# Transposing the later tiles of h by DMA, with z on VectorE and the low half of h on GpSimd

## The diff under test

From tile 7 on, ScalarE writes the normalized rows twice: as f16 (`h_row`, two buffers) and as f32 (`h`). GpSimd subtracts the one from the other and writes the low half as f16. SyncE sends each half through a DMA that transposes it, straight into `hT_hi` and `hT_lo`; TensorE waits for both to have landed. The first norm of these tiles is made three jobs ahead instead of two, so job 4 makes two of them (tiles 6 and 7). From job 4 on z is made by VectorE from PSUM in one operation, where ScalarE had made a scaled copy `az` and GpSimd the product. Tiles 0 to 6 are transposed as before. TensorE's loop over jobs 8 to 13 is unrolled.

```diff
+BY_DMA = 7
+        h_row = sb("h_row", [P, 2 * 2 * D], F16)
         def z_on_pool(j):
-            return not isinstance(j, int) or 0 < j < TILES
+            return 0 < j < E
+        def first_in(j):
+            return [i for i in (j + 2, j + 3) if 2 < i < TILES and i - (3 if i >= BY_DMA else 2) == j]
...
+            for i in range(BY_DMA, TILES):                       # SyncE
+                sp.wait_ge(h_done, i + 1)
+                sp.dma_start_transpose(block_of(hT_hi, i).rearrange("p (k t) -> p k t", k=K), row_part(i, 0))\
+                    .then_inc(hT_landed[i], 16)
+                sp.wait_ge(h_lo_done, i - BY_DMA + 1)
+                sp.dma_start_transpose(block_of(hT_lo, i).rearrange("p (k t) -> p k t", k=K), row_part(i, 1))\
+                    .then_inc(hT_landed[i], 16)
...
             def job(j):                                          # GpSimd
                 if z_on_pool(j):
                     z_of(j)
-                if not isinstance(j, int) or j + 2 < TILES:
-                    rstd_first(j + 2)
+                for i in first_in(j - 1):
+                    h_low(i)
+                for i in first_in(j):
+                    rstd_first(i)
...
+            def h_low(i):
+                if i >= BY_DMA:
+                    pool.wait_ge(h_done, i + 1)
+                    if i - 2 >= BY_DMA:
+                        pool.wait_ge(hT_landed[i - 2], 32)
+                    pool.tensor_tensor(row_part(i, 1), h[:, :], row_part(i, 0), ALU.subtract).then_inc(h_lo_done, 1)
...
             def up(j, tile, expert):                             # TensorE
-                if loading:
+                if j < BY_DMA:
                     pe.wait_ge(hT_hi_done, j + 1)
+                elif j < TILES:
+                    pe.wait_ge(hT_landed[j], 32)
...
-                if not isinstance(j, int) or j + 1 < TILES:
+                if j + 1 < BY_DMA:
                     transpose_h(j + 1)
...
-            with pe.Fori(WF_ONES + 1, TILES - 2, 2) as j:
-                job(j)
-                job(j + 1)
-            for j in range(TILES - 2, JOBS):
+            for j in range(WF_ONES + 1, JOBS):
                 job(j)
...
             def norm_first(i):                                   # ScalarE
                 act.wait_ge(nmr1_done, i + 1)
-                if not isinstance(i, int) or i > 0:
+                if i >= BY_DMA:
+                    if i - 2 >= BY_DMA:
+                        act.wait_ge(hT_landed[i - 2], 32)
+                    act.activation(row_part(i, 0), block_of(x1, i), ACT.Identity, bias=nmr1[:, :], scale=rstd1[:, :])
+                if i > BY_DMA:
+                    act.wait_ge(h_lo_done, i - BY_DMA)
+                elif i > 0:
                     act.wait_ge(hT_done, i)
                 act.activation(h[:, :], block_of(x1, i), ACT.Identity, bias=nmr1[:, :], scale=rstd1[:, :])\
                     .then_inc(h_done, 1)
...
-                if not fixed or j + 1 < TILES:
+                if j + 1 < BY_DMA:
                     hT_high(j + 1)
...
-                if not fixed or j + 2 < TILES:
-                    norm_first(j + 2)
+                for i in [2] if j == 0 else first_in(j):
+                    norm_first(i)
...
-                if not fixed or j + 1 < TILES:                   # VectorE
+                if j + 1 < BY_DMA:
                     hT_low(j + 1)
...
+                for i in new[1:]:
+                    stats_first(i)
+                    var_first(i)
+                    shift_first(i)
```

More of the change, by code:

```diff
@@ L202, in gated_experts_kernel @@
         bn2_done, mv2_done, var2_done, rstd2_done = sem("bn2_done"), sem("mv2_done"), sem("var2_done"), sem("rstd2_done")
-        h_done, hT_done = sem("h_done"), sem("hT_done")
+        h_done, hT_done, h_lo_done = sem("h_done"), sem("hT_done"), sem("h_lo_done")
+        hT_landed = {i: sem(f"hT_landed{i}") for i in range(BY_DMA, TILES)}
         hT_hi_done, hT_lo_done = sem("hT_hi_done"), sem("hT_lo_done")
@@ L241, in w_block, with row_part @@
             return t[:, bass.ds(e * (K * D) + k * D, D)]
+        def row_part(i, n):
+            at = (2 * (i % 2) + n) * D
+            return h_row[:, at:at + D]
+        def first_in(j):
+            return [i for i in (j + 2, j + 3) if 2 < i < TILES and i - (3 if i >= BY_DMA else 2) == j]
         WF_MAX, WF_ONES, WF_SCALED, WF_GRID, WF_ROUNDED = 5, 7, 8, 9, 10
@@ L357, in job @@
                     z_of(j)
-                if not isinstance(j, int) or j + 2 < TILES:
-                    rstd_first(j + 2)
-                if not isinstance(j, int) or E <= j:
+                for i in first_in(j - 1):
+                    h_low(i)
+                for i in first_in(j):
+                    rstd_first(i)
+                if E <= j:
                     rstd_second(j - E)
@@ L445, in up @@
             def up(j, tile, expert):
-                loading = not isinstance(j, int) or j < TILES
-                if loading:
+                if j < BY_DMA:
                     pe.wait_ge(hT_hi_done, j + 1)
+                elif j < TILES:
+                    pe.wait_ge(hT_landed[j], 32)
                 def lo_ready():
-                    if loading:
+                    if j < BY_DMA:
                         pe.wait_ge(hT_lo_done, j + 1)
@@ L914, in job @@
                 fixed = isinstance(j, int)
-                if not fixed or 0 < j < TILES - 2:
-                    stats_first(j + 2)
+                new = first_in(j)
+                if new:
+                    stats_first(new[0])
                 if fixed and j == TILES + E:
@@ L921, in job @@
                     shift_second(j - E - 1)
-                if not fixed or 0 < j < TILES - 2:
-                    var_first(j + 2)
+                if new:
+                    var_first(new[0])
                 if fixed and j < JOBS and not z_on_pool(j):
@@ L943, in job @@
                     add_y(j - 1)
-                if not fixed or E - 1 <= j < TILES - 2:
-                    shift_first(j + 2)
+                if E - 1 <= j and new:
+                    shift_first(new[0])
                 if not fixed or E <= j < TILES + E:
```

## The program it belongs to

```python
x = x + tanh(g_xattn[0]) * experts(layernorm(x), token_ids, ctx, ctx, ctx)   # (4, 512, 512) f32
x = x + tanh(g_ffn[0]) * ffn(layernorm(x), weight)

def experts(h, token_ids, Wg, Wu, Wd):          # E = 4 experts, all weights ctx[e], 512 x 512
    expert = minimum(clip(token_ids, 0, 24999) // 6250, 3)
    for e in range(4):
        a = h @ Wg[e].T                         # Wu is the same matrix: u = a
        y = (silu(a) * a) @ Wd[e].T
        out = where(expert == e, y, out)

def ffn(x, weight):                             # both operands quantized to fp8 e4m3 by their
    ...                                         # global maximum, product rounded to bf16
```

## Where the time went without the edit

| | |
|---|---|
| time, median of 3 runs | 205.53 us (205.48 to 206.47) |
| profiled execution: its own time, its span | 204.08 us, 202.2 us |
| busy in the span: PE, DVE, ACT, POOL | 147.7, 154.5, 116.7, 86.5 us |
| first up product of the jobs after the fourth to the last down product | about 53 to 150 us |
| mean granted TensorE clock | 0.947 of full |

### Profiler output for the unedited kernel

How to read it: one execution, slowest core, us unless ns; L and a number is a source line. 1 busy time by engine, 2 the same in 40 slices (tenths; PEclk the granted TensorE clock), 3 DMA queues, 4 the chain that set the end, 5 groups by cost and what they waited for, 6 DMA issues and landing times.

```text
span 202.2 us, 3155 instructions
## 1 busy us (share of the span) xinstructions
PE 147.7 (73%) x759; PEld 73.7 (36%) x764; DVE 154.5 (76%) x348; ACT 116.7 (58%) x178; POOL 86.5 (43%) x120
## 2 busy tenths in 40 slices
PE   0232949798999999999989999999951285566700
PEld 0101425243555455555544454455420133233200
DVE  2886799879746999987988876556687899998720
ACT  2455596887455755688956562433222987666510
POOL 7167888230334323444467854211111014556670
PEclk9999999999999999999999999999996559999975
DMA  2837998200000000000000000000000002132341
GB/s 49 333 96 199 355 406 269 64 2 0 3 0 0 2 3 0 0 3 0 2 0 0 0 0 0 5 0 0 2 0 0 3 0 83 72 156 104 157 194 66
DMA packets 5646, 13.28 MB, mean 66 GB/s; under 512 B 1024, under 2 KB 1536, under 8 KB 5632
## 3 DMA queue, kind: packets, MB, share of 16 engines
q0 software_dynamic: 2560, 8.39, 11.4%
q1 hardware_dynamic: 2784, 4.73, 6.7%
q10 hardware_dynamic: 288, 0.00, 0.1%
HBM read 8.92 MB, written 4.19 MB: 65 GB/s over the span
## 4 chain that ended last, share of the span: by engine, by line
PE 36%; DVE 29%; ACT 12%; issue 11%; POOL 8%; DMA 1%; DVEq 1%; POOLq 0%
PE four_ps L437 9%; PE four_ps L429 9%; PE four_ps L442 9%; DVE w_hi L1007 3%; PE four_ps L469 3%; DVE hT_hi L1015 3%; POOL z L353 3%; POOL x L322 3%; PE four_ps L543 2%; DVE x L1019 2%; DVE w_lo L792 2%; ACT sg L592 2%; ACT y L671 2%; ACT w L583 2%; DVE bn L800 2%
## 5 line engine op out<-in xcount | busy, mean ns | idle before, releaser
L345 POOL DMA_INDIRECT out<-x,token_of x16 | 19.3, 1208 | 25.4 <-DVE x L1019 23.0
L353 POOL TENSOR_TENSOR z<-az,sg 128x512 f32<-128x512 f32 x15 | 19.0, 1267 | 25.6 <-ACT az L594 17.2
L340 POOL TENSOR_TENSOR rstd<-var,minus_half 128x1 f32<-128x1 f32 x16 | 8.8, 549 | 47.7 <-DVE var L856 47.7
L601 ACT ACTIVATE zT_hi<-four_ps 128x512 f16<-128x512 f32 x19 | 11.3, 595 | 21.5 <-PE four_ps L469 21.5
L592 ACT ACTIVATE sg<-four_ps,job_inv_a 128x512 f32<-128x512 f32 x19 | 13.0, 685 | 17.3 <-PE four_ps L442 15.9
L429 PE MATMUL four_ps<-w_hi,hT_hi 128*128 x76 | 21.4, 393 | 1.4 <-ACT w_hi L570 1.2
L842 DVE SCALAR_TENSOR_TENSOR x<-four_ps,job_mul,x 128x512 f32 x19 | 14.2, 749 | 9.8 <-PE four_ps L442 9.5
L322 POOL DMA_INDIRECT x<-in_x,token_of x16 | 17.4, 1087 | 7.0 <-issue 4.2
L429 PE MATMUL four_ps<-w_hi,zT_hi 128*128 x76 | 19.5, 379 | 0.8 <-ACT zT_hi L601 0.8
L437 PE MATMUL four_ps<-w_lo,zT_hi 128*128 x76 | 19.5, 379 | 0.0
L442 PE MATMUL four_ps<-w_hi,zT_lo 128*128 x76 | 19.5, 379 | 0.0
(11 more groups left out here) (147 smaller groups left out, 301.6 us busy)
## 6 DMA issues: line engine op xcount, KB each, us to landing
w<-in_ctx_t SPq DMA_DIRECT2D x4, 1024.0 KB, 9.5
wf<-in_wf_t SPq DMA_DIRECT2D x1, 512.0 KB, 16.4
x<-in_x,token_of POOLq DMA_INDIRECT x16, 5.9
out<-x,token_of POOLq DMA_INDIRECT x16, 2.7
g_s<-in_g_x ACTq DMA_DIRECT2D x1, 0.5 KB, 2.8
ids_s<-in_ids SPq DMA_DIRECT2D x1, 8.0 KB, 2.6
g_s<-in_g_f ACTq DMA_DIRECT2D x1, 0.5 KB, 6.4
```

The costliest lines, as they stand in the source:

```text
L345: pool.indirect_dma_start(out, bass.IndirectOffsetOnAxis(ap=token_of[:, i:i + 1], axis=0), block_of(x1, i), None, bounds_check=T - 1).then ...
L353: pool.tensor_tensor(z[:, :], az[:, :], sg[:, :], ALU.mult).then_inc(z_done, 1)
```

## Measured

The kernel now needs 1.5% less time.

The changed kernel takes 202.97 us (median of 4 runs, 201.43 to 203.61) against 205.84 us before (4 runs): a ratio of 0.985, 95% interval 0.981 to 0.990. The profiled execution takes 201.43 us, with a span of 199.7 us against 202.2 us. The start of the last down product moves from 147.21 to 144.76 us, by 2.45 us, so nearly all of the gain lies in the job loop.

The account below looks back on a forecast made before the run. TensorE was taken to bound the job loop: twelve jobs at 5.62 instead of 6.28 us give at most 7.9 us. Less 2 us for jobs 4 to 8, about 6 us remain: 199.5 us, between 196.5 and 209 us.

Parts of the forecast that it names:

- TensorE's pace: Job loop: TensorE sets the pace; jobs 6 to 18 take 6.28 us each, 5.62 us without transpose of h or waits.
- The feared case: Nine tiles: each transposing DMA takes 5.9 us, one after the other, 11.8 us a tile; kernel slower, some 245 us.
- I take 2 us off for jobs 4 to 8: Jobs 4 to 8: VectorE, nearly full, also gets z and a second tile's statistics in job 4; 2 us less gain.
- ceiling of 7.9 us: Up products of jobs 6 to 18: 67.4 us instead of 75.3 if all twelve jobs took 5.62 us.
- neither should bound: Job loop: ScalarE, with a second norm but without az and hT's copy, and GpSimd were not to limit; no cost.
- a subtraction that nothing waits for at once: GpSimd in the job loop: swaps z for a subtraction whose result is not needed at once; no cost put on it.
- all six waits for z: Job loop before: TensorE waits 2.5 us in six waits for GpSimd's z, which stands behind the weight's rounding.

## Afterwards

### Why the prediction had the direction right and the size wrong

A step is the time from the start of one job's up product to the start of the next job's; step j begins with job j. A job without any wait takes 6.05 us if TensorE transposes a tile of h in it, and 5.62 us if it does not.

**The main cause.** The kernel is 2.87 us faster because z moved from GpSimd to VectorE. With z moved and every tile still transposed on TensorE it takes 201.09 us and starts the last down product 2.96 us earlier than before. That run keeps TensorE's loop unrolled, but nothing is left for this to have gained: the waits for z lengthened six steps of the kernel before (9 and 11 to 15) by 3.8 us in all, and with z moved only 0.8 us of this is left, in steps 7 and 13. The DMA transposes add nothing to it: with them the last down product starts 0.51 us later (144.76 against 144.25 us). They do take nine transposes of 0.43 us, 3.9 us, off TensorE. But what they put in their place, a second norm on ScalarE, a subtraction on GpSimd and two tiles in one job, makes z late, and TensorE waits for z for 3.4 us in five jobs, where with z moved alone it waits 0.5 us in one.

**Right: the direction, TensorE's pace, and the DMAs.** The forecast was 199.5 us, in a range from 196.5 to 209 us; measured 202.97 us. Where nothing is late a job takes the 5.62 us that were read from the last jobs before (steps 14 to 16). The feared case, transposing DMAs that land late, did not come: 2.3 us from issue to landing, and no up product waited.

**Wrong: "I take 2 us off for jobs 4 to 8".** The prediction took this off its ceiling of 7.9 us because VectorE was busy for 9.57 of 10 us there. The term was mis-sized: it measured 3.6 us. From the up product of job 4 to that of job 9 the kernel before took 30.48 us; at two steps of 6.05 and three of 5.62 us it would have been 28.96 us, and it took 32.57 us. Job 5 lost 1.59 us of that: the statistics of a second tile in job 4 were counted as VectorE's busy time, but the loss came from order. ScalarE runs its operations in the order written, tile 7's norms stood before SiLU of job 5, and SiLU began 2.9 us after its product was ready. With that norm put behind SiLU and z of job 5 put ahead of the column that tile 7's norm needs (`nmr`) on VectorE, and no work taken away, step 5 fell from 7.64 to 6.05 us; but half of the gain came back in step 6 (6.85 instead of 6.06 us). Job 7 lost another 1.21 us: there z stood on VectorE behind the maximum of the weight, and with the weight's quantization moved six jobs later step 7 fell from 6.83 to 5.71 us.

**Wrong: "neither should bound", of ScalarE and GpSimd, and "a subtraction that nothing waits for at once".** The prediction put the cost of these two engines' new work at nothing, so no term stood for jobs 9 to 17. There 52.15 us passed from the up product of job 9 to that of job 18, against 50.58 us at nine steps of 5.62 us: 1.6 us lost, 1.3 us of it in steps 12 and 13 (6.41 and 6.11 us). The subtraction makes the low half of h. That is needed late, but on GpSimd the power for the next tile's norm, and the second layer's, stand in line with it. Together with the weight's rounding and VectorE's statistics this closes a ring: GpSimd and VectorE wait for each other in turn, and once around takes 6.41 us, without TensorE. Busy shares could not show it: between 103 and 116 us GpSimd was busy for 9.09 of 13 us, VectorE for 11.04. Moving the weight's quantization to later jobs opened the ring: steps 12 and 13 fell to 5.86 and 5.81 us, and the last down product started 2.25 us earlier (this includes the gain in step 7). The trace before already had GpSimd's order as a limit: its z started at 101.63, 108.29, 114.95 and 121.61 us, each time right behind the weight's rounding, and steps 12 to 14 took 6.66 us.

The two shortfalls, 1.6 us each, and 0.25 us that the up product of job 4 already starts later, account for the distance from the forecast 5.9 us to the 2.45 us in the trace. The 0.25 us go with the granted clock, whose row on the page shows the mean of each 5 us in tenths; before, then after:

```profile
PEclk9999999999999999999999999999996559999975
PEclk9999996999999999999999999999997579999985
```

From 31 to 33 us the clock in the changed kernel is 0.50 of full, the lower of its two levels (1.2 GHz), and the up product of job 1 takes 4.45 us instead of 2.76. The four traces with both z on VectorE and DMA transposes all have such a fall before job 4 and the 0.25 us; the other four have neither. Why it falls only there stays open: TensorE was about as idle from 26 to 29 us in the kernel before (0.27 us busy) as in the changed one (0.26 us).

**Wrong: where the gain was to come from.** The ceiling of 7.9 us was half the transposes (3.9 us) and half the waits for z (3.8 us), and both were to be gained. Only z's half brought anything here, so the direction came out right on that half. The DMA transposes without z on VectorE take 215.87 us, slower than before, since z on GpSimd then closes longer rings of 7.0 to 7.6 us a job; z without the DMA transposes takes 201.09 us. The prediction also put all six waits for z down to the weight's rounding; four stand behind it (jobs 11 to 14), and in jobs 9 and 15 GpSimd was idle before z and waited for ScalarE.

**Shown and not shown.** That the transposes are worth something once z is punctual is shown: with the weight moved and tile 7's norm behind SiLU, the last down product starts at 141.77 us with them and at 144.15 us without. Whether the whole change is slower than z alone in time is not settled: 202.97 and 201.09 us, but their ratios to before (0.981 to 0.990 and 0.970 to 0.985) overlap, and the granted clock moves single runs by 2 us. That the one-column operations which GpSimd's work stretches (below) add to the ring's delay of z is read from the timeline and was not tried by itself.

### What to carry to other kernels

When work is taken off the engine that sets the pace, ask what its partners now do between two of its steps, in the order in which they are written: a ring over the others' queues can be longer than the step that was shortened, though no engine in it is full. A second tile squeezed into one job costs, beyond its busy time, whatever stands behind it in an engine's order; put the operation that the pacing engine waits for first, and then look whether the wait comes back one job later, as half of it did here. And a change of several parts should be tried part by part: here one part carried all of the gain, and another alone made the kernel 9 us slower.

### What the runs showed of the hardware

A transposing DMA of a 128x512 f16 tile from SBUF to SBUF took 2.3 us from issue to landing (all 18 of the changed kernel between 2.3 and 2.4; in the other runs with such DMAs the median was the same and the longest 3.5 us). On SyncE's queue one took 1.19 to 1.26 us in the changed kernel.

A VectorE operation on one column can last until GpSimd's work beside it is done. The column nmr, with two inputs in SBUF, takes 0.16 us alone, but 0.91 us when it starts at 107.20 us beside GpSimd's rounding, which runs from 106.95 to 108.10 us: it ends when that does. The larger of two columns of one element a row (L909) took 0.61 us beside the low half, and 0.16 us with GpSimd idle, in the run with z moved alone. Statistics (one input) and z (one of two inputs in PSUM) kept their 0.69 and 0.75 us beside GpSimd. The Trainium skill says in "SBUF — State Buffer", "Who interferes with whom", that a VectorE instruction with two SBUF inputs contends with a GpSimd instruction that reads SBUF, and one with at most one such input outside the 2-port modes does not; the trace agrees, with these numbers.
